# Layer 1's heads: the last copy of turned scores goes from VectorE to ScalarE

**Profiler page.** The page is one execution under the profiler, slowest core; times in us unless marked ns, Lnnn a source line. Parts: engine busy times, 40 slices in busy tenths (PEclk is TensorE's granted clock), DMA queues, the critical chain, the costliest instruction groups (busy, mean ns, idle before and its releaser), DMA issues.

```text
span 3159.9 us, 44655 instructions
## 1 busy us (share of the span) xinstructions
PE 2814.8 (89%) x16824; PEld 2373.9 (75%) x16824; DVE 1942.2 (61%) x4541; ACT 1313.1 (42%) x2160; POOL 186.7 (6%) x234
## 2 busy tenths in 40 slices
PE   5999999687876799999998787868999999999999
PEld 4788898565665688888886565646787888889998
DVE  5555434577665498878454775664788885543443
ACT  3466455454032334343443542222433334545554
POOL 1000000200022000000101100130000000000000
PEclk9899999799797999999998987879999999999999
DMA  2000112000000101101110000011100011011111
GB/s 86 27 27 28 54 41 72 1 1 18 14 31 14 67 27 41 41 27 47 34 39 1 14 1 20 5 38 40 55 33 27 27 43 38 14 63 42 44 54 41
DMA packets 33807, 105.87 MB, mean 34 GB/s; under 512 B 4220, under 2 KB 8931, under 8 KB 33213
## 3 DMA queue, kind: packets, MB, share of 16 engines
q1 hardware_dynamic: 33597, 103.02, 9.7%
HBM read 100.91 MB, written 2.10 MB: 33 GB/s over the span
## 4 chain that ended last, share of the span: by engine, by line
PE 69%; DVE 21%; issue 4%; ACT 3%; POOL 1%; SPq 0%; DMA 0%; DVEq 0%; POOLq 0%; ACTq 0%
PE wide L1100 10%; PE wide L1101 10%; PE wide L1102 10%; PE wide L1515 10%; PE bank L1100 5%; PE bank L1115 5%; PE bank L1101 5%; PE bank L1102 5%; DVE tiny L2182 2%; PE wide L1412 2%; DVE P L2426 2%; DVE MASK L2427 2%; DVE P L2435 1%; DVE MASK L2433 1%; PE bank L1600 1%
## 5 line engine op out<-in xcount | busy, mean ns | idle before, releaser
L1835 ACT ACTIVATE H_raw<-wide,cols 128x512 f32<-128x512 f32 x544 | 373.8, 689 | 863.4 <-PE wide L1102 862.5
L1515 PE MATMUL wide<-W_raw,H_raw 128*128 128x256 f32 x2176 | 521.1, 383 | 21.8 <-DVE X L2297 21.8
L1100 PE MATMUL wide<-XT_hi,W_hi 128*128 128x512 f32 x1088 | 477.8, 439 | 4.5 <-ACT H_raw L1835 2.2
L1515 PEld LDWEIGHTS wide<-W_raw,H_raw 128*128 128x128 f32 x2176 | 412.0, 191 | 87.2 <-issue 25.2
L1101 PE MATMUL wide<-XT_lo,W_hi 128*128 128x512 f32 x1088 | 431.7, 397 | 0.0
L1102 PE MATMUL wide<-XT_hi,W_lo 128*128 128x512 f32 x1088 | 429.8, 395 | 0.0
L2290 DVE TENSOR_TENSOR H_lo<-H_raw,H_hi 128x512 fp32r<-128x512 f32 x272 | 188.5, 693 | 242.6 <-ACT H_hi L1838 240.9
L1100 PE MATMUL wide<-W_hi,H_hi 128*128 128x256 f32 x1088 | 312.2, 287 | 2.9 <-DVE X L2297 2.9
L1101 PE MATMUL wide<-W_lo,H_hi 128*128 128x256 f32 x1088 | 311.6, 286 | 0.0
L1102 PE MATMUL wide<-W_hi,H_lo 128*128 128x256 f32 x1088 | 311.6, 286 | 0.0
L2032 DVE TENSOR_TENSOR W_lo<-W_raw,W_hi 128x1024 fp32r<-128x1024 f32 x102 | 124.9, 1224 | 192.6 <-ACT W_hi L1662 191.9
(11 more groups left out here) (287 smaller groups left out, 5056.0 us busy)
## 6 DMA issues: line engine op xcount, KB each, us to landing
W_raw<-in_blocks SPq DMA_DIRECT2D x136, 512.0 KB, 3.5
V_raw<-in_blocks SPq DMA_DIRECT2D x37, 512.0 KB, 4.4
X<-in_x SPq DMA_DIRECT2D x4, 512.0 KB, 6.8
V_whole<-in_up_embed SPq DMA_DIRECT2D x2, 1024.0 KB, 5.6
out<-X SPq DMA_DIRECT2D x4, 512.0 KB, 4.1
P<-in_ctxw SPq DMA_DIRECT2D x5, 256.0 KB, 4.1
rows<-in_rows SPq DMA_DIRECT2D x1, 1024.0 KB, 5.0
P<-in_ctxw SPq DMA_DIRECT2D x5, 128.0 KB, 5.1
```

The costliest lines, as they stand in the source:

```text
L1100: e.matmul(out, lh, rh, start=first, stop=False, skip_group_check=True)
L1515: m = e.matmul(out, raw[:, i * P:(i + 1) * P], j.wd[f // 4].hold.it[2][:, f % 4 * D:(f % 4 + 1) * D], start=f == 0 and i % 2 == 0, stop=f ...
L1835: e.activation(raw[:, :], j.ups[p].it[:, :], ACT.Gelu, bias=bias).then_inc(j.gelu[p][0], 1)
```

**Old kernel.**

| | before |
|---|---|
| median of three runs | 3162.78 us |
| profiled execution, its own time | 3161.75 us |
| its span in the trace | 3159.9 us |
| TensorE matmul busy | 2814.8 us (89%) |
| VectorE busy | 1942.2 us (61%) |
| ScalarE busy | 1313.1 us (42%) |
| chain that ended last, by engine | PE 69%, DVE 21%, issue 4%, ACT 3% |

**Task.**

```python
q = ln @ Wq.T
kv = jnp.concatenate([xn @ Wkv.T, ln @ Wlkv.T], axis=1)   # 77 context keys, 1024 tokens
qn = rmsnorm(q, qn_g) * SCALE
kn = rmsnorm(k, kn_g)
attn = jnp.einsum('bhid,bhjd->bhij', qn, kn)
attn = jnp.where(full_mask[:, None, None, :], attn, -jnp.finfo(attn.dtype).max)
attn = jax.nn.softmax(attn, axis=-1)
out = jnp.einsum('bhij,bhjd->bhid', attn, v)
return out @ Wo.T + bo
```

**Modification.** Of the five copies of turned scores in a pair, ScalarE made three and VectorE two (the first half of head 1 and its second half). Now ScalarE makes both copies of the second half, one behind the other, and VectorE makes only the first half of head 1.

```diff
                 for i in range(2):
                     j.ps4.append(small_banks.take())
                     j.p_turned.append(raised("p_turned"))
-                    j.pT_at.append(raised("pT_moved") if i == 1 else raised("pT_copied"))
+                    j.pT_at.append(raised("pT_copied"))
...
                     elif p == 3:
-                        e.wait_ge(*j.p_turned[3])
-                        e.activation(j.pT[1].it[:, 512:1024], j.ps4[3].it[:, :], ACT.Copy).then_inc(j.pT_at[3][0], 1)
+                        for i in range(2):
+                            e.wait_ge(*j.p_turned[3 + i])
+                            e.activation(j.pT[1 + i].it[:, 512:1024], j.ps4[3 + i].it[:, :], ACT.Copy).then_inc(j.pT_at[3 + i][0], 1)
...
-                    elif p in (2, 3):
-                        i = 2 if p == 2 else 4
-                        e.wait_ge(*j.p_turned[i])
-                        if p == 2:
-                            wait_free(j.pT[2])
-                        e.tensor_copy(j.pT[2].it[:, (p - 2) * 512:(p - 1) * 512], j.ps4[i].it[:, :]).then_inc(j.pT_at[i][0], 1)
+                    elif p == 2:
+                        e.wait_ge(*j.p_turned[2])
+                        wait_free(j.pT[2])
+                        e.tensor_copy(j.pT[2].it[:, 0:512], j.ps4[2].it[:, :]).then_inc(j.pT_at[2][0], 1)
```

**After the run.** The kernel needs nearly the same time, 0.39% more.

The kernel became slower: 3176.8 us median of six runs (3173.92 to 3177.39) against 3162.89 us for six runs of the kernel before; the ratio is 1.0039, with a 95% interval of 1.0027 to 1.0052. The profiled execution took 3176.57 us, its span 3174.7 us.

What follows compares the result with a forecast made beforehand. It took TensorE's idle time in layer 1's heads as real, with next turns bound by the second normalised head. 12 times 0.3 less 16 times 0.1 gave about 2 to 3 us: likeliest 3160 us, range 3151 to 3169.

Steps and rivals of the forecast that it cites:

- The halt: Layer 1's heads, between the value product's halves: TensorE's whole 1.38 us wait should go; 41.4 us in 30 waits.
- What it is worth: Whole kernel: little of the removed halt reaches the end, as next turns need the second normalised head; about 2 to 3 us.
- a gain of 0.3 us: Period whose turns TensorE's queue of projections holds: minus 0.3 us, in some 12 of about 16 tiles.
- a loss of 0.1 us: The other period of each tile: second normalisation estimated 0.1 us later, plus 0.1 us over about 16 tiles.
- The period with the query projections: Period from 668.21: normalisation ends 677.40, turns start 677.94, held by TensorE's own queue; at most 0.5 us to win.
- ScalarE's price for the second copy: First exponential stands behind the added copy: ScalarE chain slips 0.2 to 0.34 us, mostly hidden; second normalisation 0.1 us later.
- The step that failed: Ahead of the next turns: removing the halt gains nothing in one period, since turns follow the second normalised head.
- there nothing can be won: Period before 668.21: second normalisation ends 668.11, turns start 668.21, so removing the halt gains nothing.
- The strongest way to a slower kernel: Exponentials 0.6 us late in 32 pairs, normalisations 0.5 us: about 9 us lost, 3172 us; chance of slower 0.07.

**Why the prediction was wrong.**

**The halt.** The forecast said that TensorE's halt of 1.38 us between the halves of the value product would go, since ScalarE's copy lands in time. It did: 32 value matmuls run in one piece.

**What it is worth.** The forecast said that nearly all of it would be given back, since the next turns wait for the second normalised head, and put the gain at 2 to 3 us (its terms add up to 2.0). At full clock it came out near this. A period is the time from the turns of one pair of heads to those of the next, two to a tile. With the wait ahead of a tile's first turns filled by spare turns, they took 9.46 + 9.58 = 19.04 us against 9.47 + 9.73 = 19.20 us before the change, 0.16 us less: 2.6 us at most, if all 16 tiles won as much, and only eight ran so. The nearness is in part luck: of the two terms, a gain of 0.3 us measured 0.15 and a loss of 0.1 us measured nothing.

**Two terms in it were off, without harm.** The period with the query projections was said to be held by TensorE's own queue, with up to 0.5 us to win. In the kernel before TensorE was indeed at work up to the turns. But VectorE holds them too: the residual addition behind the normalisation frees the PSUM bank that the turns write. It ran from 677.32 to 677.80 us and the turns began 0.14 us later; after the change they again begin 0.14 us behind its end, and the trace names it as what TensorE waits for, 1.48 us. And ScalarE's price for the second copy, put at 0.2 to 0.34 us for the exponential and 0.1 us for the normalisation, was 0.12 us more for the exponential (from the start of the first maximum 1.57 us against 1.45) and nothing for the normalisation (5.89 us against 5.91).

**The step that failed.** The forecast put the return of the halt ahead of the next turns at no cost ("there nothing can be won"): its sum took each matmul's duration from the kernel before. It asked how much idle time TensorE would lose, and not where the rest of it would lie. TensorE lost none: two halts of 1.38 us in a tile became waits of 1.56 and 1.48 us ahead of the turns. In 12 of the 16 tiles the first of them follows the query scores of a later tile, eight matmuls of 77 columns spread over 1.39 us, and there the granted clock fell each time, in both traces. It was 0.55 over the next 3.1 us, near the lower level of 1.2 GHz, and back at full before the period ended. Eight turns took 1.85 us for 1.08 us and eight score matmuls 2.81 us for 1.99 us, so that period grew from 9.73 to 11.30 us.

**The main cause of the slowdown** is therefore that the new place of the copy shifted TensorE's idle time, one piece of 1.38 us before and one of 1.56 us after, from the middle of the value product to a place directly behind the query scores, where it costs the clock. The two stretches in which layer 1's heads run took 308.1 and 308.3 us in two traces, with 16 slow periods (over 10.3 us) of 30, against 298.5 and 301.5 us with 6 and 7. With the old halt put back by a bare wait, and both copies still on ScalarE, the heads took 302.1 us with 8 slow periods and the kernel 3160.35 us, 0.999 of the kernel before (0.9973 to 1.0007). With the idle time filled they took 292.3 us with 6 and the kernel 3163.24 us. What no run separates is the new place of the wait from its 0.18 us of added length, or from the changed length of a tile and so the moments at which its waits come: the kernel before also lost the clock behind query scores, though in fewer tiles. The strongest way to a slower kernel in the forecast, exponentials late by a full copy, was the wrong one: a kernel that kept the old place of the copy and had ScalarE make a copy twice, so that its first exponential started 0.30 us behind the maximum, measured 1.0003 of the kernel before (0.9990 to 1.0017).

**What stays open.** The heads explain about 8 us (308.2 against a mean of 300.0), and the two timings gave 10.7 and 13.9 us. The rest of the program, which the change does not touch, took 2865 to 2866 us against 2856 to 2861 us. But over all kernels of this study it ranged from 2855 to 2870 us, so whether those few microseconds belong to the change or to the scatter was not settled. The clock has a part there too: for the same work outside the heads TensorE's busy time was 2554.8 us with the halt put back and 2566.7 us in the change, whose rest of the span took 11.5 us longer. So the 16 us between those two kernels are only in part, 6 us, the heads'.

The Trainium skill, in "TensorE: Matmul & The Clock Gate", section "A second HAM failure mode: psum-queue depth-cycling", tells of a bf16 kernel in which short idle spells between groups of matmuls made the clock swing between its two levels, at the cost of throughput. The traces of the change agree, in fp32: 16 slow periods of 30, alternating with full ones through both stretches.

**What to carry to other kernels.**

Where another engine sets the period, taking away a wait of TensorE may only move it, as here; ask where the idle time will lie afterwards, what runs ahead of it, and whether the matmuls behind it still get the full clock. A busy time that grows at the same number of matmuls (here 2814.8 to 2823.0 us) is a sign of a lower clock somewhere in that execution, and the granted clock by windows of one period shows where. It is no proof against one edit: the kernel before with one copy made twice had 2822.4 us in its trace, at 1.0003 of the time. A wait in the middle of dense work can be cheaper than one of nearly the same length directly behind the query scores: putting it back took 6 us off the heads and 16 us off the kernel's median.

**What was not expected of the hardware.**

An idle spell of 1.56 us was enough to lose the clock: behind the query scores (1.39 us, eight matmuls of 64 x 77) it fell each of the 12 times, in both traces of the change. Neither the length nor the work ahead of it says alone what a spell does. Behind projections, spells of 1.48 us left the clock at 1.00 each time in the change, and so did spells of 1.38 to 1.40 us with the idle time filled. In the last tiles spells of 1.76 and 1.97 us also left it at 1.00 in the change, where it had been low in the period just before. With the idle time filled it had not been, and the same spells, 1.81 and 2.01 us behind the same work, lost it (periods of 10.99 and 10.91 us for 9.37 and 9.23). Whether the recent fall is the reason was not tested.

The kernel before, most of whose tiles are alike, was slow in only 6 or 7 of 30 periods, at times for longer (12.58 us).
